# Waits between groups of gathers on GpSimd, and later places for their transposes on TensorE

### What does this kernel compute?

```python
e = jnp.stack([tbl_0[ids[:, 0]], ..., tbl_25[ids[:, 25]]], axis=1)      # 512 x 26 x 128
combined = jnp.concatenate([dense[:, None, :], e], axis=1)             # 512 x 27 x 128
inter = jnp.einsum('bfd,bgd->bfg', combined, combined)[:, _IU0, _IU1]  # 512 x 351
h = jnp.concatenate([dense, inter, dense], axis=1)                     # 512 x 607
h = jnp.maximum(h @ W_top1 + b_top1, 0.0)                              # 512
h = jnp.maximum(h @ W_top2 + b_top2, 0.0)                              # 256
y = h @ W_top3                                                         # 1
```

### Which lines change?

Before GpSimd issues groups 6 and 9 to 15 it waits until the group before has arrived. In `schedule()` the forecast of landings gets these waits, two constants are altered, and a chunk is put into the one-hot stage when 4 us, not 0.5 us, have passed since its forecast landing; the limit to the first 8 chunks goes.

```diff
+RESTS = (6, 9, 10, 11, 12, 13, 14, 15)
...
-START, PAIR, FIRST_GATHER, GATHER = 8.5, 7.4, 7.5, 1.3
+START, PAIR, FIRST_GATHER, GATHER, REST, MARGIN = 8.5, 7.6, 7.5, 1.32, 2.0, 4.0
...
     def landed(q):
         tile, c = divmod(q, NC_T)
-        return FIRST_GATHER + GATHER * (tile * NG + CHUNKS[c][1] - 1)
+        return FIRST_GATHER + GATHER * (tile * NG + CHUNKS[c][1] - 1) + REST * sum(r <= q for r in RESTS)
...
-            if chunks and len(chunks) > NC_T * (TILES - 2) and landed(chunks[0]) + 0.5 <= now:
+            if chunks and landed(chunks[0]) + MARGIN <= now:
                 run(("chunk", chunks.pop(0)))
...
             for q in range(TILES * NC_T):
                 t, (lo, hi) = q // NC_T, CHUNKS[q % NC_T]
+                if q in RESTS:
+                    pool.wait_ge(xg_in[(q - 1) % XG_RING], 16 * gathers_through(q - 1))
                 if q >= XG_RING:
                     pool.wait_ge(flipped, FLIPS["chunk", q - XG_RING])
```

### Where does the old version spend its time?

The page is one execution under the profiler, slowest core; times in us unless marked ns, Lnnn a source line. Parts: engine busy times, 40 slices in busy tenths (PEclk is TensorE's granted clock), DMA queues, the critical chain, the costliest instruction groups (busy, mean ns, idle before and its releaser), DMA issues.

```text
span 117.1 us, 3365 instructions
## 1 busy us (share of the span) xinstructions
PE 99.6 (85%) x1508; PEld 82.6 (71%) x1508; DVE 66.0 (56%) x98; ACT 42.8 (37%) x64; POOL 59.5 (51%) x63
## 2 busy tenths in 40 slices
PE   4878997399999999599994778579979979999982
PEld 4755785377888876488882666468968869799870
DVE  0399999987269999999700008110911742295121
ACT  4160639310973953930705216121551031021210
POOL 2487777877776777777777777763000000000000
PEclk9999999958999999999999999999999999999999
DMA  3999499997326999412211211222000000000000
GB/s 60 287 351 368 104 373 246 379 265 270 92 87 178 381 275 259 123 45 56 62 45 45 67 50 50 67 50 50 6 3 6 6 6 0 6 0 0 6 0 1
DMA packets 5683, 13.83 MB, mean 118 GB/s; under 512 B 1838, under 2 KB 1838, under 8 KB 5668
## 3 DMA queue, kind: packets, MB, share of 16 engines
q1 hardware_dynamic: 3732, 9.67, 25.4%
q0 software_dynamic: 1792, 3.67, 11.3%
q10 hardware_dynamic: 144, 0.26, 1.3%
HBM read 13.60 MB, written 0.00 MB: 116 GB/s over the span
## 4 chain that ended last, share of the span: by engine, by line
PE 50%; POOL 24%; issue 13%; DMA 9%; DVE 1%; ACT 1%
POOL xg L277 24%; PE prod L461 11%; PE acc L495 8%; DMA xg<-table,gids 6%; PE acc L410 6%; PE acc L409 6%; PE acc L506 5%; PE flip L444 4%; PE acc L477 3%; DMA gids<-gather_ids 3%; PE flip L495 2%; PE acc L517 2%; PE flip L506 1%; PE acc L487 1%; PE flip L477 1%
## 5 line engine op out<-in xcount | busy, mean ns | idle before, releaser
L277 POOL DMA_INDIRECT xg<-table,gids x56 | 58.8, 1050 | 19.6 <-issue 16.2
L409 PE MATMUL acc<-oh,th 128*128 128x512 f32 x96 | 40.5, 422 | 1.6 <-DVE tl L338 1.6
L410 PE MATMUL acc<-oh,tl 128*128 128x512 f32 x96 | 39.3, 409 | 0.0
L345 DVE TENSOR_SCALAR oh<-tab_ids,rowno 128x1024 fp32r<-128x1024 int16 x48 | 33.6, 757 | 5.3 <-DMA tab_ids<-onehot_ids 4.0
L409 PEld LDWEIGHTS acc<-oh,th 128*128 128x128 f32 x96 | 19.1, 199 | 7.1 <-DVE tl L338 3.3
L410 PEld LDWEIGHTS acc<-oh,tl 128*128 128x128 f32 x96 | 19.2, 200 | 3.7
L306 ACT COPY xT<-acc 128x512 f32<-128x512 f32 x12 | 13.6, 1252 | 18.5 <-PE acc L410 18.5
L461 PE MATMUL prod<-xT 128*32 128x27 f32 x1024 | 13.3, 195 | 6.1 <-issue 6.0
L461 PEld LDWEIGHTS prod<-xT 128*32 128x32 f32 x1024 | 11.0, 109 | 9.1 <-issue 7.6
L338 DVE TENSOR_TENSOR tl<-tab,th 128x1024 fp32r<-128x1024 f32 (+1 forms) x15 | 14.6, 1004 | 3.4 <-ACT th L288 3.4
L311 ACT COPY xT<-flip 128x512 f32<-128x512 f32 (+1 forms) x16 | 9.7, 630 | 15.6 <-PE flip L444 15.5
(11 more groups left out here) (38 smaller groups left out, 55.1 us busy)
## 6 DMA issues: line engine op xcount, KB each, us to landing
tab<-onehot_tables SPq DMA_DIRECT2D x11, 512.0 KB, 5.3
tab_ids<-onehot_ids SPq DMA_DIRECT2D x5, 256.0 KB, 6.2
xg<-table,gids POOLq DMA_INDIRECT x56, 2.7
w1z_sb<-w1z SPq DMA_DIRECT2D x1, 702.0 KB
tab<-onehot_tables SPq DMA_DIRECT2D x2, 256.0 KB, 4.3
w1d_sb<-w1d SPq DMA_DIRECT2D x1, 512.0 KB
w_sb<-w SPq DMA_DIRECT2D x1, 512.0 KB, 11.6
tab_ids<-onehot_ids ACTq DMA_DIRECT2D x1, 256.0 KB, 4.0
```

The costliest lines, as they stand in the source:

```text
L277: pool.indirect_dma_start(xg[:, q % XG_RING, s - lo, :], None, tables[s - 1], bass.IndirectOffsetOnAxis(ap=gids[:, n:n + 1], axis=0)).then ...
L345: nc.vector.tensor_scalar(oh[:, n % OH_RING, :], tab_ids[:, p % IDS_RING, :], rowno[:, j:j + 1], None, ALU.is_equal).then_inc(oh_ready, 1)
L409: nc.tensor.matmul(out_i, th[:, p % 2, i, j, :], one, start=(j == 0), stop=False)
L410: return nc.tensor.matmul(out_i, tl[:, p % 2, i, j, :], one, start=False, stop=(j == R - 1))
```

### What were the times without the change?

| what | value |
|---|---|
| median of 3 runs | 118.9 us |
| the profiled execution's own time | 118.86 us |
| its span in the trace | 117.1 us |
| TensorE busy | 99.6 us (85%) |
| VectorE busy | 66.0 us (56%) |
| ScalarE busy | 42.8 us (37%) |
| GpSimd busy | 59.5 us (51%) |
| indirect gathers | 56, mean 1050 ns on GpSimd |
| transposes of gathers on TensorE | 56, 8.8 us, idle before them 4.7 us |

### What happened to the run time?

The edit cost 3.7% of the run time.

The changed kernel takes 125.34 us in the median of 10 runs (122.28 to 127.88), the kernel before, measured beside it, 119.42 us. The ratio of the two is 1.037, 95% interval 1.031 to 1.043: slower. The granted clock of the changed kernel differs from one execution to the next, from 0.931 to 0.972. The profiled execution took 124.33 us, its span 122.5 us.

The account below looks back on a forecast made before the run. The last gather's landing near 103.5 us was taken to bound the kernel; 18.3 us of serial work gave a span of 121.8 us, and 1.8 us between span and measured time about 123.5. Predicted 123 us, 80% range 117.5 to 127.

Parts of the forecast that it names:

- the 18.3 us that were added up: After the last gather lands: transposes and copy 1 us, last tile's Gram products 4.2 us, then what follows them.
- The one-hot stage ends near 58 us: TensorE's one-hot stage: a 4 us margin after forecast landings removes gather waits of 2.59 and 1.70 us.
- The waits were put at 3.5 us for the first and 2.5 us for each later one: GpSimd's gather queue: eight new waits cost 21 us together, so the last gather starts near 100 us.
- Behind that landing the work is serial: End of the kernel: 18.3 us of work follows the last gather's landing near 103.5 us; the span ends near 121.8 us.
- the gain of 4 us that was granted to the places: One-hot stage: removing its gather waits would by itself shorten the kernel by some 4 us.
- The other way that was forecast: GpSimd's waits cost only 1.5 us each as a drained queue lands sooner; last landing near 94.5 us, time about 114.5 us.

### Why was the prediction right on the time, and wrong on what sets the end?

The main cause of the slowdown is the waits on GpSimd, and the first of them seems to weigh most. With all eight the kernel took 122.28 to 127.88 us, with the same order on TensorE and none of them 120.33 to 120.95 us. By medians, four kernels with the new places and the wait before group 6 took 1.033 to 1.075 times as long as the kernel before, and three with the new places and without that wait 1.002 to 1.024. The waits alone, with the old places, made it 1.089 times as long (1.073 to 1.104), with 4.70 and 3.92 us of standing still at two groups. Nothing offsets this, as the new places gained nothing in the end: without any wait on GpSimd the kernel took 120.64 us in the median, 1.020 times the kernel before (1.010 to 1.031).

In the profiled execution of the changed kernel the one-hot stage is 4.4 us shorter and the second half 9.8 us longer (64.05 against 54.27 us). TensorE stands still there 2.52 and 1.78 us for groups 10 and 11, which land after their places in its fixed list, and works 5.15 us longer on the same steps, less four transposes, at a mean granted clock of 0.89 instead of 1.00. Point by point:

- Forecast 123 us, slower with a chance of 0.68; measured 125.34 us and a ratio of 1.037 (1.031 to 1.043). The direction was right; the size was right with luck, as two misses cancelled. The last gather landed near 98.7 us (96.18 and 2.5), not 103.5, and from there to the end of the span at 122.5 us it took 23.8 us, not the 18.3 us that were added up.
- "The one-hot stage ends near 58 us" was right in the changed kernel's trace (58.45 us, 1.2 us of waits left of 4.3). It isn't a dependable gain: in seven traces with the same order of this stage it ended between 58.1 and 62.7 us, with 1.0 to 3.8 us of waits for gathers left in it.
- The waits were put at 3.5 us for the first and 2.5 us for each later one, 21 us together. They measured 5.57 us and 1.84 us on average, 18.4 us together; the last gather started at 96.18 us, not 100. The later ones were too dear because the landing time is counted from the start of a gather: of the 2.5 us, 0.94 us are the issue itself, in which GpSimd doesn't wait. (The gather ahead of the wait that ended at 94.93 us had started 2.79 us before that.) A landing takes no less time for a drained queue: at least 2.5 us before the change, and 2.5 and 2.6 us for the last two gathers after it. The Trainium skill (DMA: Bandwidth & Descriptors, Anatomy of one DMA — SWDGE (gpsimd) path) gives a fixed 2 us for a transfer, most of it until the landing is confirmed. The shortest landings here, 2.5 us, are near it and somewhat longer.
- The step that failed: "Behind that landing the work is serial [...] TensorE has spare time before 103 us", that is, the last landing sets the end. It doesn't. In the changed kernel the last group is transposed at 99.64 us with no wait, and when the waits were taken away, the last gather starting at 79.61 us, it was still transposed at 98.37 us and the span was 119.0 us. The order of TensorE's own work sets the end, and what the waits cost in this trace is lost on the way, at the groups in the middle and to the clock.
- What stood in its place: the new list (the order of TensorE's steps) puts the last tile's Gram products near the very end, with little behind them to fill the gaps. Behind the one-hot stage TensorE was idle 9.97 us before the change and 9.71 us with nearly the old order there, and 11.28 to 14.62 us in five traces with the new order, none with a wait for a gather there. In these five the second half took 57.80 to 60.50 us, against 54.27 us before. In the one at full clock (58.15 us, the first of the eight waits left out) the Gram products stop 2.15 us in their middle, and VectorE's part of the last tile is waited for 1.53 us. So what the one-hot stage won is spent again in the second half; hence 120.64 us without the waits, not the gain of 4 us that was granted to the places "by itself".
- The fall of the clock was not in the sum. TensorE's idle time behind the one-hot stage was the same with all eight waits and with the first left out, 14.60 and 14.62 us: with the first left out, stops in Gram products and longer waits for VectorE stood in the place of the waits for groups 10 and 11. The second half was 64.05 us long against 58.15, and all of these 5.9 us are longer busy time (49.45 against 43.53 us) at a clock of 0.89 instead of 1.00. Nor is this one execution's chance alone: the mean granted clock was 0.944 over 13 executions of the changed kernel and 0.932 and 0.952 in the two others with all eight waits, 0.957 to 0.974 in the six with fewer or none, and 0.975 over 41 executions of the kernel before. Why it falls there is not shown. The same 24 products of the last tile's first layer took 4.54 us in the changed kernel and 2.94 us without the waits; what came before were stops of 2.23, 1.01 and 0.65 us with them and of 2.13, 0.51 and 0.65 us without, so the stops do not by themselves tell when it falls.
- The other way that was forecast, waits of only 1.5 us each and a time of 114.5 us, was nearer for the later waits (1.84 us), though not because a drained queue lands sooner; it failed on the first wait (5.57 us) and on the same belief that the last landing sets the end.

Which of the eight waits carries the loss is only partly settled. The six last alone cost nothing (119.49 against 119.2 us by medians); the seven last gave 1.024 and the first alone 1.037 by medians, the two first 1.038 (1.020 to 1.056). The first therefore seems to weigh most, but the runs of these kernels overlap, and differences of 2% between two of them are not resolved. How it costs the time is open: with it alone the last gather started at 83.35 us, against 79.61 us with no wait, and the one trace, of the fastest execution, shows no group late in the second half. That late groups are the way is shown for the old places, not for the new ones: giving groups 10 and 11 later places with all waits kept did not win the loss back (126.59 us), as TensorE stopped inside Gram products and at group 12 instead.

### What carries over to other kernels?

A producer that has slack at the end may have none in the middle: ask for each group when it lands against its place in the consumer's fixed list, not only for the last one. Before a wait is priced by its idle time, look at what the consumer would stop for in its stead, as two waits here were replaced by three other stops when they were avoided. A list fitted to late data keeps its cost when the data come early. And look at the granted clock as well as at the idle time: here the lower clock took 5.15 us, more than the 4.6 us of added idle time.

### What was not expected of the hardware?

TensorE stops inside a run of Gram products that waits for nothing in the kernel: 2.23 us after 170 products in the changed kernel, 1.86 to 2.57 us at the same place in the traces of six others with this end of the list. The stops go with the number of instructions: in eight traces TensorE ran 125 to 127, 254, 380 or 381, 507 or 761 products and transposes from one to the next, each time within two of a multiple of 127, and `schedule()` reckons with one at every 256 words, two for a product. In the seven traces the queue of the instructions moved a packet 2.4 to 2.7 us before the end of the stop behind the 170 products (at about 102.3 us in the changed kernel, whose stop lasts from 102.82 to 105.05 us); that the stop is the fetch of instructions was not tested. (The 2.31 us ahead of the first Gram products are another thing: there ScalarE copies the last features until 0.1 us before, in both kernels.) Where TensorE stood still for gathers, between 62 and 100 us of the changed kernel, there was no such stop; with groups 10 and 11 moved two came back, of 0.92 and 1.81 us.

GpSimd's issue did not get faster with a drained queue: 0.94 us for a gather and 0.30 us between two, in the quiet part of both kernels.
